# Attention logits: the maxima row held four times, one pass of four 32-row products for two key tiles, PSUM areas handed out anew

## The diff under test

`shift` holds the row of each head twice, on partitions 0, 32, 64 and 96, and `one_row` has its ones there; the row is written by four transfers. The shifts of tiles u and u + 1 for both heads are four products of 32 rows each, issued before the sums of tile u, and they start the accumulation; the products of high and low parts follow and end it. The areas of logits and of maxima are handed out anew, the order of tiles and maxima in a stage changes, and the waits with it.

```diff
--- before.py
+++ after.py
@@ -385,8 +385,8 @@
 
 
 HEAD_MAXIMA = (1, 0, 1, 0)
-MAXIMA = (1, 3, 1, 0)
-LOGITS = (0, 2, 0, 2)
+MAXIMA = (3, 3, 1, 2)
+LOGITS = (0, 1, 2, 0)
 
 
 def attention(nc, t, dram, sh, routing):
@@ -494,9 +494,9 @@
             def max_row(p, b):
 
                 sp.wait_ge(s["max_done"], 32 * b + 4 * p + 4)
-                for hh in range(2):
-                    sp.dma_start(shift[64 * hh:64 * hh + 1, p % 2, :].bitcast(F32).rearrange("o (p j) -> o p j", j=4),
-                                 negmax[:, p % 2, hh, :].bitcast(F32)).then_inc(s_row[p % 2], 16)
+                for r in range(4):
+                    sp.dma_start(shift[32 * r:32 * r + 1, p % 2, :].bitcast(F32).rearrange("o (p j) -> o p j", j=4),
+                                 negmax[:, p % 2, r % 2, :].bitcast(F32)).then_inc(s_row[p % 2], 16)
 
             def denominators(n):
 
@@ -571,20 +571,24 @@
                                    start=True, stop=True)
                 mm.then_inc(s["mx_done"], 1)
 
-            def scores(p, u, b):
+            def shifts(p, u, b):
+
+                if u == 0:
+                    pe.wait_ge(s_row[p % 2], 64 * of_parity(b, p))
+                for r in range(4):
+                    own = slice(32 * r, 32 * r + 32)
+                    pe.matmul(logits_area(u + r // 2)[:, r % 2, :], one_row[own, :], shift[own, p % 2, :],
+                              start=True, stop=False)
+
+            def scores(p, u):
 
 
                 out, slot, keys = logits_area(u), p % 2, slice(u * P, u * P + P)
-                for left, right, start in ((hi, hi, True), (hi, lo, False), (lo, hi, False)):
+                for left, right, stop in ((hi, hi, False), (hi, lo, False), (lo, hi, True)):
                     for hh in range(2):
                         own = slice(64 * hh, 64 * hh + 64)
-                        pe.matmul(out[:, hh, :], left["k"][own, slot, keys], right["q"][own, slot, :],
-                                  start=start, stop=False)
-                if u == 0:
-                    pe.wait_ge(s_row[p % 2], 32 * of_parity(b, p))
-                for hh in range(2):
-                    own = slice(64 * hh, 64 * hh + 64)
-                    mm = pe.matmul(out[:, hh, :], one_row[own, :], shift[own, slot, :], start=False, stop=True)
+                        mm = pe.matmul(out[:, hh, :], left["k"][own, slot, keys], right["q"][own, slot, :],
+                                       start=False, stop=stop)
                 mm.then_inc(s["st_done"], 1)
 
             def attend(out, p, b):
@@ -656,30 +660,31 @@
                     follows = i < 7 or not last
                     pe.wait_ge(s["max_done"], 32 * b + 4 * i + 4)
                     pe.wait_ge(s["lo_done"], 16 * b + 2 * i + 2)
-                    scores(i, 0, b)
+                    if not (first and i == 0):
+                        pe.wait_ge(s["exp_done"], 32 * b + 4 * i)
+                    shifts(i, 0, b)
+                    scores(i, 0)
+                    scores(i, 1)
                     if follows:
                         pe.wait_ge(s["hi_done"], 16 * b + 2 * nxt + 2)
+                        pe.wait_ge(s["lo_done"], 16 * b + 2 * nxt + 2)
                         maxima(0)
                     if i % 2 == 0 and not (first and i == 0):
                         pe.wait_ge(s["den_copied"], 4 * b + i // 2)
                     if first and i == 0:
                         pe.wait_ge(s["lo_done"], 4)
-                    elif last and i == 7:
-                        pe.wait_ge(s["exp_done"], 32 * b + 28)
-                    elif i != 6:
+                    elif i != 6 and not (last and i == 7):
                         pe.wait_ge(s["v_copied"], 8 * b + (3 + i if i < 6 else 10))
-                    scores(i, 1, b)
-                    if follows:
-                        pe.wait_ge(s["lo_done"], 16 * b + 2 * nxt + 2)
-                        maxima(1)
                     pe.wait_ge(s["exp_done"], 32 * b + 4 * i + 1)
-                    scores(i, 2, b)
+                    shifts(i, 2, b)
+                    scores(i, 2)
                     if follows:
                         pe.wait_ge(s["max_done"], 32 * b + 4 * nxt + 1)
+                        maxima(1)
+                    scores(i, 3)
+                    if follows:
+                        pe.wait_ge(s["exp_done"], 32 * b + 4 * i + 2)
                         maxima(2)
-                    pe.wait_ge(s["exp_done"], 32 * b + 4 * i + 2)
-                    scores(i, 3, b)
-                    if follows:
                         pe.wait_ge(s["exp_done"], 32 * b + 4 * i + 3)
                         maxima(3)
                         pe.wait_ge(s["max_done"], 32 * b + 4 * nxt + 2)
@@ -703,6 +708,7 @@
                         transpose_x(b + 1)
                     if last and i == 7:
                         pe.wait_ge(s["sums_step"], 24 * b + 21)
+                        pe.wait_ge(s["exp_done"], 32 * b + 30)
                         last_denominators(area[1][:, 0, :], [prob_sums[:, 0]])
                         pe.wait_ge(s["o_done"], 8 * b + 6)
                     if not (first and i == 0):
@@ -710,8 +716,8 @@
                     if i == 6 and not last:
                         pe.wait_ge(s["xT_hi_done"], b + 2)
                         pe.wait_ge(s["xT_lo_done"], b + 2)
-                    if not (i == 5 or last and i >= 6):
-                        pe.wait_ge(s["exp_done"], 32 * b + 4 * i + 4)
+                    if not (last and i >= 6):
+                        pe.wait_ge(s["max_done"], 32 * b + 4 * i + 8)
                     if first and i == 0:
                         pe.wait_ge(s["w_hi_rest"], 3)
                         pe.wait_ge(s["w_lo_rest"], 3)
@@ -863,8 +869,9 @@
             nc.vector.memset(one_row[:, :].bitcast(F32), 0.0).then_inc(s["row_step"], 1)
             nc.vector.memset(ones[:, :], 1.0).then_inc(s["setup"], 1)
             dve.wait_ge(s["row_step"], 1)
-            nc.vector.memset(one_row[0:1, :].bitcast(F32), 1.0)
-            nc.vector.memset(one_row[64:65, :].bitcast(F32), 1.0).then_inc(s["setup"], 1)
+            for r in range(4):
+                last = nc.vector.memset(one_row[32 * r:32 * r + 1, :].bitcast(F32), 1.0)
+            last.then_inc(s["setup"], 1)
 
             def layer_norm(bb, at):
 
```

## The computation

```python
x = L0_attn_query                      # (8, 512, 128) float32
x = x + attention(layernorm(x))        # 16 heads of 64
x = x + ffn(layernorm(x))              # rms norm, nearest of 8 centroids, that expert's gated MLP

def attention(query):
    q = einsum('bnd,hde->bhne', query, Wq) / sqrt(64)
    k = einsum('bmd,hde->bhme', query, Wk)
    v = einsum('bmd,hde->bhme', query, Wv)
    attn = softmax(einsum('bhne,bhme->bhnm', q, k), axis=-1)
    out = einsum('bhnm,bhme->bnhe', attn, v)
    return dot(swapaxes(out, -1, -2).reshape(B, N, E * H), Wp) + bp
```

## The kernel as it stood

| what | value |
|---|---|
| time, median of 3 runs | 990.36 us (989.2 to 993.14) |
| profiled execution | 990.92 us, span 989.2 us |
| PE busy | 912.9 us (92%) |
| POOL busy | 670.7 us (68%) |
| DVE busy | 639.9 us (65%) |
| ACT busy | 499.5 us (50%) |
| products with the row of ones (L587) | 512, 103.0 us busy |
| exponentials (L797) | 256, mean 1026 ns |
| maxima reductions (L904) | 256, mean 1213 and 1226 ns |

### One profiled run, no edit

One profiled execution on the slowest core, in us unless ns is written; L12 is line 12 of the kernel. 1 busy time (PEld: TensorE's weight loads), 2 busy tenths in 40 slices (PEclk: granted clock), 3 DMA queues, 4 the chain that ended last, 5 costly groups with the idle time before them and its releaser, 6 DMA issues. The chain is left out here.

```text
span 989.2 us, 16440 instructions
## 1 busy us (share of the span) xinstructions
PE 912.9 (92%) x5284; PEld 545.2 (55%) x5285; DVE 639.9 (65%) x1054; ACT 499.5 (50%) x788; POOL 670.7 (68%) x416
## 2 busy tenths in 40 slices
PE   4989999999999999999999999999999999924996
PEld 2645555655555555555555556555555555313885
DVE  4685647776577748773877477765777477453664
ACT  3545546655375546553655466554755465142442
POOL 3677666868587758776777768685877586533665
PEclk9999999999999999999999999999999999955998
DMA  4411110101010101010100110010011010154341
GB/s 74 105 39 23 23 24 23 23 23 44 22 22 22 44 1 31 13 44 22 22 22 22 44 22 22 22 44 22 22 22 44 2 27 19 43 186 107 101 107 34
DMA packets 68960, 39.08 MB, mean 40 GB/s; under 512 B 40241, under 2 KB 57781, under 8 KB 68928
## 3 DMA queue, kind: packets, MB, share of 16 engines
q1 hardware_dynamic: 61984, 31.31, 13.3%
q0 software_dynamic: 2816, 6.32, 1.9%
q10 hardware_dynamic: 4128, 1.05, 0.6%
HBM read 29.45 MB, written 9.19 MB: 39 GB/s over the span
## 5 line engine op out<-in xcount | busy, mean ns | idle before, releaser
L1031 POOL TENSOR_TENSOR prob_sums<-prob_sums,probs 128x1024 f32<-128x1024 f32 x127 | 302.2, 2379 | 12.0
L797 ACT ACTIVATE probs<-logits 128x1024 f32<-128x1024 f32 x256 | 262.5, 1026 | 78.5 <-PE logits L587 55.2
L1027 POOL TENSOR_TENSOR prob_sums<-probs 128x1024 f32<-128x1024 f32 x64 | 152.0, 2376 | 206.3 <-ACT probs L797 198.3
L904 DVE TENSOR_REDUCE negmax<-logits 128x2 fp32r<-128x1024 f32 x193 | 231.3, 1213 | 56.1 <-PE logits L570 54.5
L598 PE MATMUL W<-probs,V 128*64 128x512 f32 x1024 | 233.8, 598 | 0.0
L909 DVE COPY V<-logits 128x512 f32<-128x512 f32 x62 | 42.7, 689 | 148.9 <-PE logits L562 148.8
L598 PEld LDWEIGHTS W<-probs,V 128*64 128x64 f32 x1024 | 68.4, 136 | 124.5 <-issue 118.3
L802 ACT ACTIVATE out_T<-W 128x512 f32<-128x512 f32 x62 | 37.1, 598 | 166.8 <-PE W L598 166.3
L581 PE MATMUL logits<-q_hi,k_hi 64*128 64x512 f32 x512 | 109.5, 423 | 6.0 <-DVE k_lo L899 3.3
L587 PE MATMUL logits<-shift,one_row 64*128 64x512 f32 x512 | 103.0, 398 | 3.2 <-DMA shift<-negmax 3.1
L581 PE MATMUL logits<-q_hi,k_lo 64*128 64x512 f32 x512 | 102.2, 394 | 0.0
(11 more groups left out here) (234 smaller groups left out, 1429.5 us busy)
## 6 DMA issues: line engine op xcount, KB each, us to landing
rden_rows<-rden_rows_dram SPq DMA_DIRECT2D x62, 256.0 KB, 4.0
rest<-sorted_rows_dram SPq DMA_DIRECT2D x40, 64.5 KB, 1.9
xb<-sorted_rows_dram SPq DMA_DIRECT2D x40, 64.0 KB, 1.9
sorted_rows_dram<-filling SPq DMA_DIRECT2D x16, 128.5 KB, 3.5
x_all<-in_x SPq DMA_DIRECT2D x8, 256.0 KB, 3.7
shift<-negmax SPq DMA_DIRECT2D x128, 2.0 KB, 2.0
up_raw<-in_up_w SPq DMA_DIRECT2D x1, 2048.0 KB, 9.5
den<-den_rows SPq DMA_DIRECT2D x124, 2.0 KB
```

The lines of the kernel that those rows point to most:

```text
L797: nc.scalar.activation(probs[:, p % 2, :, u, :], logits_area(u)[:, :, :], ACT.Exp, scale=0.125).then_inc(s["exp_done"], 1)
L904: nc.vector.tensor_reduce(negmax[:, p % 2, :, j], maxima_area(j, head)[:, :, :], AX.X, ALU.max, negate=True).then_inc(s["max_done"], 1)
L1027: nc.gpsimd.tensor_tensor(total, probs[:, p % 2, :, 0, :], probs[:, p % 2, :, 1, :], ALU.add).then_inc(s["sums_step"], 1)
L1031: nc.gpsimd.tensor_tensor(total, total, probs[:, p % 2, :, u, :], ALU.add).then_inc(s["sums_step"], 1)
```

## Timing with the edit

New time over old: 1.0554, so slower.

The kernel after takes 1045.26 us (1044.48 to 1046.35, 4 runs), the kernel before 991.19 us in the same comparison: ratio 1.0554, 95% interval 1.0531 to 1.0577. It is slower by 54 us, where 10 us had been forecast.

A forecast was written before the change was run, and what follows sets the result against it. TensorE was taken to bound the attention part, held by ScalarE inside a stage. Late rows and later attend summed to 8 x 0.65 + 64 x 0.08 = 10 us more: 1000 us, range 982 to 1012.

The forecast's parts named there:

- Two passes fewer out of twenty save 0.5 us a pair: TensorE before attend: two passes fewer, 0.26 us each at most, at most 33 us over 64 pairs, little on the path.
- The exponentials keep their bound: Third exponential ends near 337.8, then the fourth maxima product can run; attend starts as before, 0 to 0.2 us lost.
- Attend waits for the second of two maxima reductions: Before attend: two 1.23 us reductions in series, each about 0.45 us behind its product, end about 5.15 us into the stage.
- The row costs 0.65 us, once a batch: Next stage's first pass waits for the fourth row transfer, landing at 344.90: 11.75 us instead of 11.09, charged once a batch.
- The way out that was named: Near 975 us if exponentials run closer together and stages hide the row, so half of 33 us arrives; faster 0.2.

## Review

### Why the prediction was wrong

The forecast was 1000 us (982 to 1012), slower than before by 10 us. The kernel took 1045.26 us against 991.19. In a stage, TensorE computes the four tiles of logits of one pair of heads, with the shift by the row of negated maxima, and the rough logits for the next pair's maxima; then it runs attend, the products of probabilities with V. The direction was right and the size off by a factor of five. The sum had two terms of 5 us each, a later start of attend and a late row; the traces show some 29 and 28 us for them.

**Main cause.** The packed pass of shifts stands in front of its two tiles, where TensorE waits for the row and for the first exponential, and it saves no TensorE time, since going to 32-row products and back costs more than the pass that is saved. TensorE's idle time before the shift products grew from 3.2 to 52.3 us, 49 of the 54 us. Both parts were measured by runs. Starting from the changed kernel (ratio 1.0554 to before), moving each shift pass behind the first of its two tiles and the first maxima product behind tile 0 gives 1.0363: 19 us by the ratios, 13 by the times (1032.16 us). The waits fall to 12.3 us, but they had hidden the changes of height, which now show. In that order, giving the shift products 64 rows instead of 32, two passes in place of one, gives 1.0128: 23 us by the ratios, 30 by the times (1002.58 us), and 3.6 us in each middle batch, which is then as long as before the change (105.1 us). What is left, 1.3%, is near the cost of four row transfers in place of two, which alone added 0.8% to the kernel before (999.12 us).

**Two passes fewer out of twenty save 0.5 us a pair.** This step failed. The forecast let little of that saving reach the time, but it counted no cost against it. It took a pass of four 32-row products for an ordinary pass. Ordinary passes are 0.23 us apart; going from 64-row to 32-row products and back costs another 0.52 us in the middle of a sequence (intervals of 0.33, 0.43 and 0.46 us instead of 0.70 for three). So a pass that replaces two takes 0.23 + 0.52 = 0.75 us where they take 0.47. With the height of the shift products as the only edit, the kernel before went from about 990 to 1085.65 us: 95 us for 256 such passes, 0.37 us each, as part of the 0.52 us falls into waits that were there before. At a stage's front, where TensorE comes from 128-row products anyway, one 32-row pass and two 64-row passes cost the same (0.78 and 0.80 us with the interval behind them). The second pass of shifts stands behind a wait for the first exponential, and from there on both forms take 0.77 us. That is why a return to 64 rows in the changed order alone gave nothing (1047.67 us).

**The exponentials keep their bound, so attend starts 5.2 to 5.4 us into the stage, 0.08 us a stage in the sum.** This step failed by its size. Attend starts at 5.6 to 5.7 us, 0.46 us later at the median; over 63 stages that is 29 us, where the sum had 5. The trace shows how. The first exponential starts 1.46 us into the stage instead of 1.25, as it is 0.44 us from the first shift pass to the next. Then the shifts of tile 2 wait for it, and only then can tile 2 run: its exponential starts 1.44 us after those shifts, so ScalarE stands idle for 0.58 us between its second and third exponential. Before, tile 2 was nearly done by then, and the four exponentials ran 1.13 us apart. The forecast had named that wait but had put nothing behind it. Taking it away is not enough, though: with both moves TensorE no longer waits for an exponential there, and the part before attend stays at 5.72 us, as each shift pass now costs its change of height. With 64 rows it is 5.15.

**Attend waits for the second of two maxima reductions, which run in series and end 5.15 us into the stage.** Half of this held. Attend does wait for the second: in the changed kernel it starts 0.14 us behind its end at the median and with both moves 0.05 us, where it was 1.3 us before. But it ends at 5.56 us and not at 5.15, and not because of the first. With the first maxima product three passes earlier, the part before attend stayed at 5.69 us and the kernel at 1.0548 of before. The second reduction is late because its product stands behind tile 2.

**The row costs 0.65 us, once a batch, 5 us in the sum.** The mechanism was right: the row now gates a stage's first pass, and in stages whose queue first carries the denominators it arrives late. The size was wrong: TensorE's idle time that a late row ends grew from 3.1 to 31.5 us. In a batch's first stage the row transfers start at 8.60 us and not at 7.98, since the reciprocal ahead of them waits in VectorE's queue behind the later second reduction. The fourth is issued 1.85 us after that and lands 2.5 us later, not 2.0: the 2.0 us was the median of all row transfers, and these are issued behind two 256 KB broadcasts. The trace of the kernel before had it too: in this stage its two row transfers landed 3.0 to 3.3 us after issue. Together 8.60 + 1.85 + 2.5 = 12.95 us, and the next stage starts at 13.05, where 11.75 had been forecast. It also happens in more stages than one in a batch: at the median stages 0, 2, 4 and 6 grew by 1.7, 1.1, 1.3 and 0.65 us, attend's delay included, and the last batch's short stage grew by 5.5 us. With only the shift pass moved, three passes later, the kernel took 1031.60 us, stage 0 came back to 11.66 us and the short one to 9.39 from 14.29. With two of the four transfers left out, the kernel took 1033.93 us, 11 us less, while the part before attend stayed at 5.68 us.

**The way out that was named,** a gain down to 975 us from tighter exponentials, did not come: they are further apart, not closer.

The runs leave open how the 11 us of the first batch in the changed kernel divide between the transfers, which share their queue with input loads there, and the rest. Leaving two of the four transfers out took 3.6 us off this batch, and adding two to the kernel before added 5.8. The granted clock has a share: it was 0.86 from 23 to 35 us before and 1.00 in the rest of the batch, and in the changed kernel it was 0.63 from 23 to 35 us, after TensorE had stood idle for 6.2 us, and 0.93, 0.96 and 0.89 in the three stretches of 15 us from 60 to 105 us. No run issued the row transfers ahead of the broadcasts, so that these delay them is read from the traces and not shown.

### What to carry to other kernels

Before packing small products into shorter row tiles, compare the interval from the pass before to the pass after next, not the busy time of the group: busy time fell from 103.0 to 65.8 us here while the kernel lost 54 us. A short pass of another height pays only if what it replaces takes longer than the pass itself together with the change of height and the return (0.23 + 0.52 us here, more than three ordinary passes). Where the shape changed anyway, one such pass in place of two only broke even here. An operand that arrives late belongs as late in an accumulation as it can be; put in front, its wait holds all that could have run ahead of it (with the shifts moved back, the waits for the row fell from 31.5 to 11.8 us). And the median landing time of all transfers is the wrong one where large transfers were issued just before: ask the trace for that stage's own.

### What the runs showed of the hardware that was not expected

- The change between 64-row and 32-row products costs 0.52 us there and back, with two products in the pass or with four, and a pass of four products in different row quarters takes no longer than one of two (0.43 us to the next pass in both).
- Coming from 128-row to 64-row products, as at the front of a stage of the kernel before, the intervals before and behind the first 64-row pass are 0.33 and 0.34 us instead of 0.23 each. So one change costs about 0.2 us here, and the two changes to 32 rows and back about 0.26 each.
- In the stages looked at, a 2 KB row transfer landed 1.9 to 2.0 us after issue by itself, and 2.5 to 3.4 us after issue when it followed two 256 KB broadcasts on the same queue. The Trainium skill, DMA: Bandwidth & Descriptors, Anatomy of one DMA, gives about 2.0 us as the fixed cost of a transfer issued from GpSimd. The row transfers here are issued from SyncE, and their median is the same (2.0 us), but those behind the broadcasts take longer.
